# Two Fourier layers on eight cores: the first column groups and the units start one step sooner, and the last image loads are narrower

### What is the reference?

```python
# layer 0; _gn is a group norm over pairs of channels
x = x + _L0(_gn(x))
# _L0: rfftn over both axes, the lowest 16 x 16 modes times w[x, y, i, o], inverse,
#      plus the skip: x @ skip_kernel + skip_bias
# layer 1
x = x + _L1(_gn(x))
# _L1: rfft2, the lowest 32 x 32 modes times fw1 (into rows 0..31) and fw2 (into the
#      last 32 rows), irfft2 -> out;  relu(out @ W + b + out)
```

### Which lines change?

The first block's column groups 0 to 2 are made in step 6 and 3 to 7 in step 7, and units start in step 7 and are spread so that they end two steps before the last weights. DVE does the first columns ahead of the first two splits. DVE takes the bottom half of each turned T, ACT the top half. In `norms`, GpSimd's sum waits for DVE's last sum and a run of filler matmuls is 12 instead of 20. Of the 12 image loads, the last three pairs of tiles become six single tiles, so 9 single loads close the image.

```diff
--- before.py
+++ after.py
@@ -84,7 +84,7 @@
 WIDTHS = [4, 4] + [8] * 14 + [4, 4]
 TILES = len(WIDTHS)
 AT = [sum(WIDTHS[:t]) for t in range(TILES)]
-LOAD_TILES = [1, 1, 1] + [2] * 6 + [1, 1, 1]
+LOAD_TILES = [1, 1, 1] + [2] * 3 + [1] * 9
 LOADS = len(LOAD_TILES)
 LOAD_FIRST = [sum(LOAD_TILES[:n]) for n in range(LOADS)]
 LOAD_AT = [AT[first] for first in LOAD_FIRST] + [P]
@@ -343,7 +343,7 @@
 
 
 XH = K0 // 2
-WARM = 6, 34, 20, 16
+WARM = 6, 34, 12, 16
 UW = 4
 EARLY = 8
 
@@ -471,6 +471,7 @@
             pool.wait_ge(modes_split, 2)
 
             pool.wait_ge(T_ready, 4)
+            pool.wait_ge(sums_ready, 6)
             for q in range(2):
                 nc.gpsimd.tensor_tensor(corner[:, q], corner[:, q], S[:, q], ALU.add).then_inc(corner_ready, 1)
                 pool.wait_ge(corner_ready, q + 1)
@@ -855,13 +856,21 @@
 
 
         PLANES_0 = 3
-        FIRST_COLUMNS = {6: range(0, 3), 7: range(3, 6), 8: range(6, 8)}
-        START = 8
+        FIRST_COLUMNS = {6: range(0, 3), 7: range(3, 8)}
+        START = 7
+        UNITS_END = STEPS - 2
+
+        def turned_of_step(n, side):
+
+            g, _, places = group_of(n)
+            half = (top, bottom)[side]
+            return (T[g % 2][half, places[side], :].rearrange("p (h j e) -> p h j e", h=2, e=8),
+                    ps_T[half, 0:P].rearrange("p (j k h e) -> p k h j e", k=BATCH // 2, h=2, e=8)[:, n % BATCH // 2], g)
 
         def units_at(step):
 
             def until(step):
-                return min(UNITS, max(0, -(-(step - START) * UNITS // (STEPS - START))))
+                return min(UNITS, max(0, -(-(step - START) * UNITS // (UNITS_END - START))))
             return range(until(step), until(step + 1))
 
         def columns_at(u):
@@ -987,14 +996,10 @@
 
                     act.wait_ge(T_ready, step // BATCH)
                     for k in range(BATCH // 2):
-                        g, _, places = group_of(step - BATCH + 2 * k)
+                        dst, src, g = turned_of_step(step - BATCH + 2 * k, 0)
                         if g >= 2 and k == 0:
                             act.wait_ge(project_ready, g - 1)
-                        for half, i in zip((top, bottom), places):
-                            nc.scalar.activation(
-                                T[g % 2][half, i, :].rearrange("p (h j e) -> p h j e", h=2, e=8),
-                                ps_T[half, 0:P].rearrange("p (j k h e) -> p k h j e", k=BATCH // 2, h=2, e=8)[:, k], ACT.Copy
-                                ).then_inc(T_taken, 1)
+                        nc.scalar.activation(dst, src, ACT.Copy).then_inc(T_taken, 1)
                 if step in project_at:
                     g = project_at[step]
                     n = len(GROUP_KS[g])
@@ -1029,6 +1034,14 @@
                 dve.wait_ge(turn_high, u + 1)
                 nc.vector.tensor_tensor(part_of(u, 1), turned_of(u), part_of(u, 0), ALU.subtract).then_inc(turn_split, 1)
 
+            def take_turned(step):
+                dve.wait_ge(T_ready, step // BATCH)
+                for k in range(BATCH // 2):
+                    dst, src, g = turned_of_step(step - BATCH + 2 * k, 1)
+                    if g >= 2 and k == 0:
+                        dve.wait_ge(project_ready, g - 1)
+                    nc.vector.tensor_copy(dst, src).then_inc(T_taken, 1)
+
             def pick(n):
 
                 dve.wait_ge(ring_used, CONV_CHUNKS + 2 * BATCH * (n + 1))
@@ -1050,10 +1063,11 @@
 
             for step in range(SPAN):
                 units = units_at(step)
-                if step == START:
-                    split(0)
-                for u in units[:1]:
-                    next_unit(u)
+                if step != START:
+                    for u in units[:1]:
+                        next_unit(u)
+                if step % BATCH == 0 and step:
+                    take_turned(step)
                 if step < STEPS and step % BATCH == BATCH - 1:
                     pick(step // BATCH)
                 if step == PLANES_0:
@@ -1067,6 +1081,10 @@
                                               planes[:, :, D0_AT:D0_AT + 2 * K0]).then_inc(planes_0_again, 1)
                 for n in FIRST_COLUMNS.get(step, ()):
                     columns(n)
+                if step == START:
+                    split(0)
+                    for u in units[:1]:
+                        next_unit(u)
                 for u in units[:1]:
                     next_columns(u)
                 if step in project_at:
```

### What does the profiler show before the change?

How to read it: one execution, slowest core, us unless ns; L and a number is a source line. 1 busy time by engine, 2 the same in 40 slices (tenths; PEclk the granted TensorE clock), 3 DMA queues, 4 the chain that set the end, 5 groups by cost and what they waited for, 6 DMA issues and landing times. The chain is left out here.

```text
span 407.4 us, 8525 instructions; the slowest of 8 cores (389.3 to 407.4 us)
## 1 busy us (share of the span) xinstructions
PE 344.7 (85%) x3429; PEld 189.7 (47%) x3429; DVE 236.8 (58%) x410; ACT 209.8 (51%) x447; POOL 71.4 (18%) x130
## 2 busy tenths in 40 slices
PE   0768779998999759999899999999999994898880
PEld 0435447663373222354444444444443433787770
DVE  0579887447874823654454455655444334988881
ACT  2376874442346535564655556656545453665430
POOL 0023441020014000100000000000000151255550
PEclk9979999988878756888888889999999996999996
DMA  7999970399998982999979899999999950259997
GB/s 184 317 332 320 311 247 3 101 297 325 330 314 243 261 286 103 291 337 306 326 247 306 288 280 322 338 318 332 322 325 323 335 224 2 106 236 343 349 338 288
DMA packets 32903, 110.56 MB, mean 271 GB/s; under 512 B 3040, under 2 KB 5728, under 8 KB 32864
## 3 DMA queue, kind: packets, MB, share of 16 engines
q1 hardware_dynamic: 32576, 109.46, 81.6%
q10 hardware_dynamic: 288, 0.56, 0.6%
HBM read 93.23 MB, written 16.78 MB: 270 GB/s over the span
## 5 line engine op out<-in xcount | busy, mean ns | idle before, releaser
L1142 PE MATMUL ps_mix<-ring,padded 128*32 128x512 f32 x488 | 80.1, 668 | 3.3 <-DMA ring<-in_fw 3.2
L1030 DVE TENSOR_TENSOR x_turned<-ps_turn,x_turned 128x512 f16<-128x512 f32 x56 | 38.7, 691 | 55.3 <-ACT x_turned L954 55.0
L1165 PE MATMUL ps_y<-x_turned,apply 128*128 128x512 f16 x192 | 57.4, 411 | 5.8 <-ACT image L964 5.8
L964 ACT ACTIVATE image<-ps_y 128x512 f32<-128x512 f32 x64 | 38.3, 599 | 34.8 <-PE ps_y L1153 34.2
L224 DVE TENSOR_TENSOR parts<-image,parts 128x512 f16<-128x512 f32 (+1 forms) x58 | 42.4, 795 | 20.3 <-ACT parts L191 20.3
L264 PE MATMUL row_ps<-parts,dft_constants 128*64 128x512 f16 (+1 forms) x216 | 28.1, 387 | 22.3 <-DVE parts L224 22.0
L904 POOL COPY padded<-shared 128x32 f32<-128x32 f32 x64 | 14.5, 232 | 184.6 <-PE ps_mix L1142 179.3
L191 ACT ACTIVATE parts<-image 128x512 f16<-128x512 f32 (+1 forms) x72 | 35.2, 568 | 22.4 <-DMA image<-in_x 22.4
L1130 PE MATMUL ps_turn<-constants,image 128*128 128x128 f32 x224 | 36.3, 287 | 0.0
L1395 PE MATMUL ps_wave<-late_constants,high_tile 128*128 128x256 f16 x128 | 29.7, 273 | 6.6 <-DVE low_tile L1352 6.6
L1165 PEld LDWEIGHTS ps_y<-x_turned,apply 128*128 128x128 f16 x192 | 15.6, 103 | 39.4 <-issue 31.8
(11 more groups left out here) (165 smaller groups left out, 490.3 us busy)
## 6 DMA issues: line engine op xcount, KB each, us to landing
ring<-in_fw SPq DMA_DIRECT2D x122, 512.0 KB, 8.0
out_y<-image SPq DMA_DIRECT2D x14, 1024.0 KB, 7.0
image<-in_x SPq DMA_DIRECT2D x12, 1024.0 KB, 23.0
shared<-in_conv SPq DMA_DIRECT2D x9, 512.0 KB, 10.5
ring<-in_conv SPq DMA_DIRECT2D x7, 512.0 KB, 12.1
shared<-in_fw SPq DMA_DIRECT2D x6, 512.0 KB, 14.3
image<-in_x SPq DMA_DIRECT2D x8, 256.0 KB, 9.5
image<-in_x SPq DMA_DIRECT2D x4, 512.0 KB, 15.4
```

The lines of the kernel that those rows point to most:

```text
L964: nc.scalar.activation(image_of(u), ps_y[:, :].rearrange("p (v hh h) -> p v hh h", v=2, hh=2), ACT.Copy, scale=1 / 16).then_inc(y_taken, 1)
L1030: nc.vector.tensor_tensor(part_of(u, 1), turned_of(u), part_of(u, 0), ALU.subtract).then_inc(turn_split, 1)
L1142: last = nc.tensor.matmul(ps_mix[k % 2][32 * j:32 * (j + 1), :, :].rearrange("p e o -> p (e o)"), padded[:, s, j, :], weights[:, j % 2 * 5 ...
L1165: nc.tensor.matmul(ps_y[:, :], apply[:, q, :], x_turned[u % 2][:, p, :], start=(n == 0), stop=False)
```

### How long did it take before?

| what | value |
|---|---|
| median of 3 runs | 408.6 us |
| the profiled execution's own time | 409.35 us |
| its span, slowest core (core 5) | 407.4 us |
| spans of the 8 cores | 389.3 to 407.4 us |
| busy share of the span: PE, DVE, ACT, POOL | 85%, 58%, 51%, 18% |
| bytes moved | 110.56 MB, mean 271 GB/s |

### Did it help?

New time over old: 0.9896, so faster.

After the change the kernel takes 403.23 us (median of 4 runs, 401.62 to 403.94), before it 407.50 us (4 runs, 405.84 to 409.19): a ratio of 0.9896, 95% interval 0.9853 to 0.9938. Medians here are over all runs, while ratios and their intervals use only runs in which no die of the chip was slowed, so the gap of two medians and the ratio beside it can differ by some tenths of a percent. The profiled execution took 402.54 us; its slowest core, core 5 again, has a span of 400.5 us, and the spans of the eight cores lie between 396.9 and 400.5 us.

What follows compares the result with a forecast made beforehand. In the fw stream DMA or low-clock PE bounds the kernel, at the units' start only a chain of waits. Start 5, end 1.5, loads 1 make 7.5 us, less about 0.5 for denser units: 401.6 us, range 396.5 to 407.0.

Steps and rivals of the forecast that it cites:

- Start of the units: Wait chain around steps 8 and 9: moved one step forward, step 9 about 4 us sooner, one unit more done, together 5 us.
- The step that failed: At the units' start, no ring slot comes free while PE waits for first columns; about 8 us of DMA time lost.
- The row that the step rested on: Profile window 145 to 160 us before the change: DMA busy 0.45 of the time, clock 0.53.
- Narrow loads: Image loading: ACT starts a pair at the 16-wide landing; narrower loads let half that work start sooner, 1 us.
- Denser units: Mix steps: 64 units packed into 55 steps instead of 56, PE full at the low clock, costing about 0.5 us.
- The rival named in the prediction: In the mix, PE stays at low clock longer and denser steps overrun the DMA stream; near 411 us; slower: 0.06.
- Its other half: In the mix, PE, relieved of its pause, stays at its low clock longer; no separate size given.
- End of the mix: After step 63's weights: about 1 us from DVE masking sooner, half a microsecond from its T evictions share, 1.5 us.
- Norms: In the norms, the shorter warm-up and later GpSimd sum may give some tenths; not in the sum.

### Why the time was right and the reasons mostly were not

The forecast was 401.6 us with a range of 396.5 to 407.0, faster by over 1% at 0.75. Measured were 403.23 us against 407.50, a ratio of 0.9896 (0.9853 to 0.9938), which is just over 1% with an interval that reaches below it. The main cause of the outcome is the narrower image loads: as the only edit they took the kernel from 406.86 to 403.22 us (0.9915), and with them undone and all else kept it took 406.11 us (0.9980 of before, an interval that holds no change). The earlier start of the units (the 64 pieces of layer 0's work) gains and their early end loses, and the two about cancel. The sum of the prediction was 5 us for the start, 1.5 for the end and 1 for the loads, less 0.5 for the denser units. That is a gain of 7.0 us where 4.2 were measured by the ratio. The total is nearer than its terms because the start was put too high by about as much as the loads were put too low, and the time is nearer than the gain because the kernel before ran at 407.50 us here and not at the 408.6 that the forecast started from. Both are luck.

- **Start of the units, 5 us expected: 2.6 us measured** (the start alone 405.03 us against 406.86, 0.9935; interval 1.1 to 4.2 us). The step that failed is that about 8 us of DMA time were lost at the old start and that the earlier start would give most of it back. The pause did not go, it went ahead of step 8's weights: PE waited 4.45 us there for column groups that DVE had still to copy, instead of 3.91 us behind them, and the DMA's idle time over 120 to 160 us was 10.4 us instead of 10.3 on core 5, and 10.0 instead of 8.2 on the median core. What the start gave is one unit more done in the same time, and so 31 instead of 32 units behind the 9th T, the 9th of 16 transposes of mixed modes: that stretch took 86.2 us with the start alone and 87.7 with only the loads or only the norms changed. The row that the step rested on was also unlucky. It was the slowest core of one execution, whose clock stood at 0.50 for 17 us at that point (141.6 to 158.6 us) and not for 7 to 10 us as on the cores around it. Over 145 to 160 us its DMA idled 8.3 us, that of the other seven cores 3.9 to 5.9.
- **Narrow loads, 1 us expected: 3.5 us measured** (interval 1.9 to 5.0). The mechanism was the predicted one: work on half of a pair may begin sooner, and all that follows the load is a serial chain. The size was off. ScalarE's group of 8 splits before the change, 4.27 us long and started on one landing, would have given half of it, 2.1 us, and the Gram matrix at the end of that chain was copied 2.0 us sooner by the mean of the profiles (67.7 us in five with wide loads, 65.7 in three with narrow ones). The rest, about 1.5 us, is inside the interval, and its cause is open.
- **Denser units, 0.5 us expected: more, and the exact price is open.** As the only edit besides DVE's half of the evictions, the early end made the kernel 0.43% slower (1.0043, interval 1.0005 to 1.0080, or 0.2 to 3.3 us). With it undone the whole change took 400.54 us instead of 403.23; by the ratios to before that is 0.6 us, by the median core's span 3.4 us (395.8 against 399.2). In the traces, 28 units instead of 27 between the 3rd and the 9th T took 85.2 to 85.5 us instead of 83.3 to 84.1. The rival named in the prediction, denser steps that overrun the stream, is real, only not so strong as its 411 us. Its other half, that PE would stay at its low clock for longer, did not come: the clock rose at 240 to 244 us before and after. The prediction had PE full at the low clock, and then charged it for one step out of 56 instead of for the units that come ahead of every later T.
- **End of the mix, 1.5 us expected: about that, at the end itself.** From the last weights to the last stage's first column product the median core took 8.6 us before and 6.9 after; with the early end undone 7.7. From the last T to that product it is 6.1 us before and 5.4 after, and 5.3 with the early end undone, so DVE's half of the evictions has some 0.7 us and the freed queue the rest. What each is worth in the kernel's time was not tried apart.
- **Norms, some tenths expected: not told from nothing in the time**, 0.9981 (0.9944 to 1.0017) as the only edit. In the traces the mix starts 0.5 to 1 us sooner behind the Gram matrix.

The fastest kernel measured is therefore none of the two compared but the change without its early end, 400.54 us, or 0.9880 (0.9842 to 0.9917) of before. That it beats the whole change is shown by the traces and by the spans of its cores; by the kernel's time the intervals overlap.

### What carries over to other kernels?

Where a load feeds a serial chain, try halving the last loads first: here everything behind inherited the time. Before work is moved to shorten a tail, ask in which stage it lands: work put into a stretch that its transfers bound costs little, but in a stretch where PE is the bound, as here at a clock of 0.81, it delays the stream, and the stretch that its transfers bound did not give that back (86.9 us with 30 units left, 86.2 with 31). And read a wait on the median core before its length goes into a sum; a wait that moves with its cause (the columns that DVE still has to finish) is not a wait removed.

### What did the runs show of the hardware?

The granted clock fell to 0.81 at 78 to 83 us and rose to 1.00 at 240.0 to 243.6 us, in 60 of the 64 cores of the eight profiles; the other four never had the 0.81. The cores and kernels were at different steps when it rose: the 9th T came at 238.7 to 251.0 us in these cores. So the rise kept closer to the time since the start than to the work. PE was as busy behind it as ahead: 39.75 of 40 us before 240 us and 38.96 of 40 behind, on core 1 after the change. The Trainium skill (TensorE: Matmul & The Clock Gate, "Seeing it yourself") tells of a limit of 13/16 once three cores of a die run dense matmuls, held while the load lasts. The level agrees with the 0.81 of the rows; the hold does not, as the load went on and the limit ended, and neither does its reach, as it is said to take the whole die and two of a die's four cores went without it in two of the profiles.

Now and then a core has a clock of 0.50, its lower level of 1.2 GHz, for 14 to 17 us in the norms, with PE busy nearly all the time. The window 97 to 114 us of core 0 with the start alone, and of the same core before:

```profile
97.00:114.00 17.00, 17.00 (x114) 5.11 (x111) 9.18 (x17) 3.88 (x9) 0.00 (x0) 0.50 0.95 327
```

```profile
97.00:114.00 17.00, 15.68 (x149) 6.79 (x149) 13.85 (x27) 6.16 (x16) 0.00 (x0) 0.81 1.01 331
```

That core began the mix at 127.6 us, the median core at 121.3, and its span was 402.8 us against a median of 400.4. Such a stretch stands in six cores, in four of the five profiles with wide loads and in none of the three with narrow ones. With so few profiles this is no proof that the loads prevent it. If they did, the slowest core should gain more by them than the median one. It gained 3.3 us (mean time of the kernel over the runs that the ratio uses, 406.9 before and 403.6 with the loads alone) and the median core 2.8 us (mean of its span, 401.5 and 398.7), a difference within the scatter of the runs.
